# Local transformer without the idle transposes on TensorE

## The diff under test

All calls of `stay_awake` and the function itself are removed: 14 behind the scores, three ahead of each of 12 turned heads, 10 behind the shift of the second normalization and 4 at the end of a layer, 64 a layer. Nothing else differs.

```diff
--- before.py
+++ after.py
@@ -1223,11 +1223,6 @@
             with pool.Fori(1, DEPTH) as i:
                 body(i)
 
-        def stay_awake(pe, bank, n):
-
-            for _ in range(n):
-                pe.transpose(c.bank(bank)[:, 0:P], c.ident[:, :], c.ident[:, :])
-
         @block.tensor
         def _(pe):
             pe.wait_ge(made_mask, 3)
@@ -1269,7 +1264,6 @@
                         mm = pe.matmul(c.bank(4 + 2 * half + par)[:, (t % 4) * S:(t % 4 + 1) * S],
                                        qkT[0][lo:lo + LD, t, :], qkT[1][lo:lo + LD, t, :], start=False, stop=(t % 4 == 3))
                     mm.then_inc(scores_made, 1)
-                stay_awake(pe, 0, 14)
 
                 def turn_probs(hh):
                     pe.wait_ge(scaled, LH * i + hh + 1)
@@ -1288,11 +1282,9 @@
                     return mm
 
                 for hh in range(HALF):
-                    stay_awake(pe, 3, 3)
                     mm = turn_probs(hh)
                 mm.then_inc(p_turned, 1)
                 for hh in range(HALF, HALF + 4):
-                    stay_awake(pe, 3, 3)
                     turn_probs(hh)
                 for hh in range(HALF + 4, LH):
                     mm = turn_probs(hh)
@@ -1308,7 +1300,6 @@
                 project(1).then_inc(wo_made, 1)
                 pe.wait_ge(mid_ready, i + 1)
                 pe.matmul(c.bank(1)[:, 0:P], shift[:, :], y[:, P:D], start=True, stop=True).then_inc(shift_made, 1)
-                stay_awake(pe, 7, 10)
                 pe.wait_ge(norm.out, i + 1)
                 for k in range(KT):
                     mm = pe.transpose(c.bank(2 - 2 * k)[:, 0:S], c.xn[:, k * P:(k + 1) * P], c.ident[:, :])
@@ -1330,7 +1321,6 @@
                     pe.wait_ge(hT_ready, FT * i + t + 1)
                     mm = pe.matmul(c.bank(6)[:, 0:D], hT[0:m, t, :], w2[0:m, t, :], start=(t == 0), stop=(t == FT - 1))
                 mm.then_inc(w2_made, 1)
-                stay_awake(pe, 0, 4)
             body(0)
             with pe.Fori(1, DEPTH) as i:
                 body(i)
```

## The computation

```python
def attn_layer(x, Wqkv, qs, ksc, Wo):          # x (1, 128, 256); 16 heads of 64
    q, k, v = heads(x @ Wqkv)                  # Wqkv (256, 3072)
    q = rotary(l2norm(q) * qs, scale)
    k = rotary(l2norm(k) * ksc, 1 / scale)
    return local_attention(q, k, v) @ Wo       # softmax(8 q k^T), causal, window 64

def ffn_layer(x, g, bln, W1, b1, W2, b2):
    a, gate = split(layernorm(x) * g + bln @ W1 + b1)
    return a * gelu(gate) @ W2 + b2            # inner width 682

for i in range(6):
    x = attn_layer(shift_tokens(x), ...) + x
    x = ffn_layer(shift_tokens(x), ...) + x
```

## Where the time went without the edit

| | before |
|---|---|
| median of the timed runs | 1400.7 us |
| profiled execution, its own time | 1405.11 us |
| span of its profile | 1403.4 us |
| mean granted TensorE clock over the span | 0.959 |
| TensorE busy | 1281.0 us (91%) |
| VectorE busy | 923.6 us (66%) |
| ScalarE busy | 850.2 us (61%) |
| local transformer, layer 0 to layer 5 | about 562 to 848 us of the span |
| a layer of the loop | about 48 us |

### One profiled run, no edit

The page is one execution under the profiler, slowest core; times in us unless marked ns, Lnnn a source line. Parts: engine busy times, 40 slices in busy tenths (PEclk is TensorE's granted clock), DMA queues, the critical chain, the costliest instruction groups (busy, mean ns, idle before and its releaser), DMA issues. The chain is left out here.

```text
span 1403.4 us, 30971 instructions
## 1 busy us (share of the span) xinstructions
PE 1281.0 (91%) x12035; PEld 926.7 (66%) x12035; DVE 923.6 (66%) x1890; ACT 850.2 (61%) x1543; POOL 106.8 (8%) x168
## 2 busy tenths in 40 slices
PE   5999998999999976999898986899999999997588
PEld 5988886555555434656765764577777777775488
DVE  6355554999999514654665464899999999972510
ACT  4555552887888861433543451588888888885232
POOL 3000001100000001110111011000000000000100
PEclk9999999999999986999999997799999999998889
DMA  3899985504150016542344307799999999938141
GB/s 113 281 293 297 291 286 180 82 13 59 25 110 2 2 36 258 214 180 91 120 149 161 108 0 309 268 361 371 348 368 353 377 355 352 375 112 309 83 151 34
DMA packets 84896, 276.25 MB, mean 197 GB/s; under 512 B 10076, under 2 KB 53472, under 8 KB 78464
## 3 DMA queue, kind: packets, MB, share of 16 engines
q1 hardware_dynamic: 84768, 274.48, 56.4%
HBM read 229.36 MB, written 45.09 MB: 196 GB/s over the span
## 5 line engine op out<-in xcount | busy, mean ns | idle before, releaser
L650 ACT ACTIVATE ctx_tiles_then_probT<-banks 128x512 f32<-128x512 f32 (+1 forms) x400 | 213.8, 586 | 55.8 <-PE banks L543 55.3
L2226 ACT ACTIVATE biased_scores<-biased_scores,biased_neg_max 128x896 f32<-128x896 f32 x224 | 234.5, 1047 | 20.6 <-DVE biased_neg_max L2263 20.6
L2257 DVE CUSTOM_DVE_ANT_0 biased_scores<-banks,biased_scores 128x896 f32<-128x896 f32 x224 | 243.4, 1089 | 0.0
L2179 PE MATMUL banks<-ident,biased_scores 128*128 128x128 f32 x1568 | 221.2, 281 | 3.6 <-ACT biased_probT L2233 3.5
L703 DVE TENSOR_REDUCE gqa_chunk_max<-banks 128x1 f32<-128x1024 f32 (+1 forms) x182 | 209.2, 1162 | 18.0 <-PE banks L515 13.6
L2179 PEld LDWEIGHTS banks<-ident,biased_scores 128*128 128x128 f32 x1568 | 169.6, 142 | 57.3 <-issue 57.3
L2233 ACT COPY biased_probT<-banks 128x512 f32<-128x512 f32 x224 | 131.4, 587 | 53.1 <-PE banks L2179 51.0
L2270 DVE COPY biased_probT<-banks 128x384 f32<-128x384 f32 x224 | 124.4, 556 | 32.9 <-PE banks L2179 29.3
L2193 PE MATMUL banks<-biased_probT,biased_wq_then_v 128*32 128x128 f32 x3136 | 119.6, 276 | 0.7 <-DVE biased_probT L2270 0.7
L490 PE MATMUL banks<-ctx_parts_then_keys,kv_parts_then_qb 128*128 128x448 f32 (+1 forms) x504 | 108.4, 372 | 0.0
L2193 PEld LDWEIGHTS banks<-biased_probT,biased_wq_then_v 128*32 128x32 f32 x3136 | 89.5, 109 | 19.6 <-issue 18.6
(11 more groups left out here) (356 smaller groups left out, 1828.1 us busy)
## 6 DMA issues: line engine op xcount, KB each, us to landing
biased_scores<-in_bias SPq DMA_DIRECT2D x112, 896.0 KB, 6.8
keys_scratch<-keys_out SPq DMA_DIRECT2D x140, 224.0 KB, 3.4
biased_keys<-keys_scratch SPq DMA_DIRECT2D x16, 1568.0 KB, 9.4
loc_wqkv<-in_loc_Wqkv SPq DMA_DIRECT2D x6, 3072.0 KB, 10.2
biased_scores<-in_moe_W SPq DMA_DIRECT2D x13, 1024.0 KB, 6.8
ctx_tiles_then_probT<-in_ctxT SPq DMA_DIRECT2D x14, 896.0 KB, 6.0
values_scratch<-_then_weights_then_v_raw SPq DMA_DIRECT2D x7, 1792.0 KB, 7.6
_then_weights_then_v_raw<-values_scratch SPq DMA_DIRECT2D x16, 784.0 KB, 8.8
```

The lines of the kernel that those rows point to most:

```text
L650: act.activation(probT[n % PT].rearrange("p b s -> p (b s)")[:, 0:wide], c.bank(4 + n % TURNED)[:, 0:wide], ACT.Exp).then_inc(exped, 1)
L2179: mm = pe.transpose(turn_bank[u][:, (b - b0) * S:(b - b0 + 1) * S], region(e)[:, b * P:(b + 1) * P], c.ident[:, :])
L2226: act.activation(region(e), region(e), ACT.Exp, bias=neg_max[h % 2][:, 0:1]).then_inc(exped, 1)
L2257: dve.tensor_tensor_reduce(part, c.ps[:, first:first + 2, 0:HALF_RUN], part, 1.0, LOWEST, ALU.add, ALU.max, unit_max[h % 2][:, n:n + 1]).t ...
```

## On the chip

Change in run time: +1.8%.

The kernel after takes 1426.5 us in the median of 4 runs (1424.2 to 1440.0), the kernel before 1403.5 us beside it (4 runs, 1400.1 to 1417.9). The ratio is 1.0181 with a 95% interval of 1.0143 to 1.0218: slower by some 23 to 25 us. The profiled execution of after took 1424.18 us, its span is 1422.5 us.

A forecast was written before the change was run, and what follows sets the result against it. The six local layers were taken as bound by one short chain of work passed between TensorE, VectorE and ScalarE. Clock falls at 3 us a layer add 18 us: 1400.7 + 18 = 1419 us, range 1400 to 1437 us.

The forecast's parts named there:

- The mechanism: Six local layers: without idle transposes TensorE's granted clock falls and dense products behind run slower; 18 us more in all.
- its discount: Six layers: 3 us a layer taken instead of 4, as some falls would be missed or partly hidden behind other engines.
- twelve falls: Softmax and second normalization: two falls a layer over six layers, 2 us each, 24 us in all.
- the removal frees at most 1 us: Six layers: hardly any of the idle transposes' 53.1 us of TensorE time lies on the path; at most 1 us saved.
- the clock of before was 1.00 in all these layers: Six layers before the change: granted clock 1.00 in every window of them that the forecast read.
- the clock falls in both pauses: Softmax, left with 16 short transposes in about 7 us, and second normalization, losing its fillers: a fall to 1.2 GHz in each.
- a fall costs 2 us, and 3 us a layer in all: Dense products behind both pauses: 2 us a fall, two falls a layer, taken as 3 us a layer, 18 us.
- four dense microseconds at half rate: Dense work behind each fall: about four microseconds until the clock returns, half of them lost, 2 us.
- the losers: Dense products said to follow the two falls: weighing and output projection, then the two feed-forward products; 3 us a layer.
- the transposes already there might hold the clock: Pauses: real transposes and dense work before them keep 2.4 GHz, kernel takes 1400 us; chance of within 0.5% was 20%.

## Looking back

### Why the prediction was right, and which term was small

**What made the kernel slower.** The granted TensorE clock. Without the idle transposes it falls to 0.50 (1.2 GHz) in the softmax and again in the pause of the second normalization of nearly every layer, stays there for about 7 us each time, and the dense products behind the two pauses run their first part at that rate. The six layers take 311.1 us instead of 288.6 us: of these 22.6 us, 13.4 us stand between the addition of the projection and the first gated tile, nearly all in the first feed-forward product, 6.9 us in weighing and projection, and 2.4 us in the rest (1.8 us of them in one layer where the clock also fell over the scores). The proof that it is the clock and not the standing still: with only the softmax's fillers kept, two layers in a row had the same 1.87 us wait ahead of the same product, which took 6.05 us at a clock of 1.00 and 8.34 us where its first 4.9 us ran at 0.50. The Trainium skill's page "TensorE: Matmul & The Clock Gate", section "What's actually happening", has an idle array at 1.2 GHz and a busy one at 2.4 GHz; these rows show the same two levels, though ahead of a fall the array was thinly used and not idle (with the 36 fillers between the turned heads taken out, it was busy for 2.14 of the 4 us at whose end the clock fell).

**Direction and size.** The forecast was 1419 us, 18 us more, in a range of 1400 to 1437. Measured were 1426.5 us and a ratio of 1.0181 (1.0143 to 1.0218), which on 1403.5 us is 20 to 31 us more. The mechanism was the forecast one and the time lies in the range. Before its discount the forecast stood at 24 us, close to the 22.6 us that the six layers lost, but that is chance: it gave 2 us to each of twelve falls, where one kind cost more, the other less, and one fall did not come.

**That the removal frees at most 1 us.** Held. With only the 14 behind the scores taken out the kernel took 1404.7 us beside 1403.9 us (ratio 0.9988 to 1.0033), and with the ten of the normalization and the four at the end of a layer taken out the feed-forward product began 3.87 us behind the addition of the projection, as against 3.88 us before (read in a layer where the clock stayed up). With the 36 between the turned heads taken out, the stretch from the first maximum to the copy of the last turned heads took 10.27 us, as against 10.15 us, so these free nothing either. The fillers stood in time in which TensorE otherwise waits for ScalarE and VectorE.

**That the clock of before was 1.00 in all these layers.** True from 580 us on, and so for all five layers of the loop. In layer 0 of the kernel before, which begins near 558 us, it was 0.50 until about 562.4 us and again from 576.1 to 579.5 us, so the fillers kept the clock up there only from the softmax on. The sum does not suffer: up to its softmax layer 0 took 21.4 us after and 21.5 us before.

**That the clock falls in both pauses.** Held, in the softmax in all six layers and in the normalization in five. With the normalization's ten put back alone, the feed-forward part returned to the time of before and the kernel took 1415.2 us; with the softmax's fifty put back alone, the weighing and projection returned and it took 1417.8 us.

**That a fall costs 2 us, and 3 us a layer in all.** This is the term that was mis-sized. The forecast took four dense microseconds at half rate for each fall and discounted both pauses alike. Measured is 3.8 us a layer (22.6 / 6), and the two falls differ: 2.7 us (13.4 / 5) for the one ahead of the feed-forward product, which in the layer read ran its first 5.2 us at 0.50 (702.6 to 707.8 us), and 1.1 us (6.9 / 6) for the one in the softmax, much of which is over while TensorE still waits for ScalarE's exponentials (4.3 of the 6.9 us in that layer). The second feed-forward product, counted among the losers, took 3.05 us in both kernels. Nothing was hidden behind the other engines in the first case, so the discount was wrong there.

**That the transposes already there might hold the clock.** In the softmax they did not, and in the normalization in only one layer of six. With the 36 fillers between the turned heads taken out and the 14 ahead kept, the clock still fell in all six layers and the kernel took 1416.9 us. The fillers that do the holding are these 36 and the ten.

### What to carry to other kernels

Work that no one waits for can still be worth its place: before idle instructions on TensorE are removed, look at the granted clock in the pauses they fill and at what runs dense behind them. The price of a fall is half of the part of the low stretch that lies on TensorE's own critical work (5.2 us at 0.50 for 2.7 us lost, in the layer read), so fillers pay most ahead of a long product. Judge each group by itself: of the 22.6 us here, the six layers lose 10.6 us when the 36 between the turned heads are taken out and 10.9 us when the ten of the normalization are, with the four at the end of a layer, and nothing when the 14 behind the scores are. The four at the end of a layer were never taken out alone; whether they hold off the fall over the scores, seen in one layer of the kernel without any fillers, is not shown.

### What the runs showed of the hardware

- A transpose is enough to hold the clock: windows filled with nothing but idle transposes and the turned heads (21 of them in the 2 us from 681 us) kept 1.00 in all loop layers. The Trainium skill's page "TensorE: Matmul & The Clock Gate", section "Part 4: PE-mode transpose", says that the full clock does not engage for transposes, as they don't count as busy in the same way. Here the measurement decides: with 36 of them out the clock fell to 0.50 in each softmax, with them in it stayed at 1.00.
- The same pause need not always lower the clock. In the run with the softmax's fillers alone the normalization's 1.87 us wait was followed by 0.50 in one layer and by 1.00 in the layer before it; in the kernel after, the last layer's feed-forward part took the 9.05 us of before. A low stretch within the layers was about 3.4, 6.8 or 10.2 us long. What decides that was not isolated.
- Not all of the difference lies in the block. What follows it, the same code in all six profiles, took 555.7 to 557.4 us in four of them and 561.7 and 561.8 us in two; in these two the low stretch that begins 18 to 20 us behind the block lasted 34 us instead of 27. It adds to those two kernels' times (the 50 alone, and all but the 36) and is no loss of the six layers. Whether it follows from the fillers or from chance was not tested.
